# The product of state and C: both halves on GpSimd in a selective-scan recurrence

**Trace summary.** One profiled execution on the slowest core, in us unless ns is written; L12 is line 12 of the kernel. 1 busy time (PEld: TensorE's weight loads), 2 busy tenths in 40 slices (PEclk: granted clock), 3 DMA queues, 4 the chain that ended last, 5 costly groups with the idle time before them and its releaser, 6 DMA issues.

```text
span 841.4 us, 10451 instructions
## 1 busy us (share of the span) xinstructions
PE 676.4 (80%) x3440; PEld 441.4 (52%) x3441; DVE 553.2 (66%) x934; ACT 343.8 (41%) x458; POOL 135.4 (16%) x100
## 2 busy tenths in 40 slices
PE   1453676686769999994989999999753999999993
PEld 1111232233558888884444344343442888888871
DVE  3479999996996565655656666762446565666534
ACT  1254443434433333430505444445022665566630
POOL 0811122221770000000000000000002222222110
PEclk9866989877869999996959999999855999999996
DMA  4100000000200111102000000000911931111104
GB/s 90 38 0 0 0 0 0 0 0 1 75 25 27 50 37 37 50 1 100 1 0 1 2 1 1 2 1 1 309 51 32 333 123 37 37 36 33 31 19 157
DMA packets 32187, 36.59 MB, mean 43 GB/s; under 512 B 6762, under 2 KB 28509, under 8 KB 32157
## 3 DMA queue, kind: packets, MB, share of 16 engines
q1 hardware_dynamic: 29948, 30.16, 11.2%
q0 software_dynamic: 2208, 6.03, 2.4%
HBM read 31.08 MB, written 5.11 MB: 43 GB/s over the span
## 4 chain that ended last, share of the span: by engine, by line
PE 70%; DVE 16%; issue 8%; DMA 2%; ACT 2%; SPq 1%; POOL 1%; DVEq 0%; ACTq 0%; POOLq 0%
PE ps L712 10%; PE ps L1545 10%; PE ps L1530 8%; PE ps L997 8%; PE ps L1021 6%; PE ps L724 6%; PE ps L394 4%; PE ps L1042 4%; PE ps L1539 2%; DVE arena_high L324 2%; DMA posT<-in_fside_BxSx 2%; PE ps L985 2%; DVE arena L269 2%; DVE xn L179 1%; PE ps L1053 1%
## 5 line engine op out<-in xcount | busy, mean ns | idle before, releaser
L997 PE MATMUL ps<-arena 32*128 32x512 f32 x256 | 105.8, 718 | 1.1 <-DVE arena L1171 1.0
L394 PE MATMUL ps<-arena_high,ident 128*128 128x512 f32 x128 | 74.8, 715 | 38.0 <-DVE arena_high L329 38.0
L1171 DVE TENSOR_REDUCE arena<-ps 128x2 f32<-128x512 f32 x128 | 83.2, 688 | 29.4 <-PE ps L997 28.4
L712 PE MATMUL ps<-xr,gu_r 128*128 128x512 f32 x384 | 95.2, 405 | 7.2 <-DVE gu_r L638 3.9
L1635 DVE TENSOR_TENSOR up_r<-arena,up_r 128x1024 fp32r<-128x1024 f32 x46 | 56.3, 1226 | 65.3 <-ACT up_r L1587 65.3
L1127 ACT ACTIVATE arena_high<-ps 128x1024 f32<-128x1024 f32 x64 | 63.0, 1022 | 68.4 <-PE ps L1026 68.4
L1545 PE MATMUL ps<-arena,arena_high 128*128 x368 | 85.0, 385 | 1.9 <-ACT arena_high L1597 1.9
L712 PEld LDWEIGHTS ps<-xr,gu_r 128*128 128x128 f32 x384 | 74.0, 196 | 23.3 <-DVE gu_r L638 3.9
L1545 PEld LDWEIGHTS ps<-arena,arena_high 128*128 128x128 f32 x368 | 69.3, 193 | 11.1 <-issue 2.1
L1530 PE MATMUL ps<-up_r,xt_r 128*128 128x512 f32 x276 | 71.1, 407 | 3.0 <-DVE xt_r L1638 3.0
L184 POOL TENSOR_TENSOR rstd<-vareps,minushalf 128x8 f32<-128x8 f32 x4 | 8.5, 2134 | 392.4 <-DVE vareps L174 392.4
(11 more groups left out here) (281 smaller groups left out, 1043.9 us busy)
## 6 DMA issues: line engine op xcount, KB each, us to landing
arena<-in_L_ffn_w SPq DMA_DIRECT2D x16, 1024.0 KB, 7.9
arena<-in_L_ffn_Wg SPq DMA_DIRECT2D x8, 256.0 KB, 2.9
arena<-in_L_ffn_Wu SPq DMA_DIRECT2D x8, 256.0 KB, 3.5
arena<-in_L_ffn_Wd SPq DMA_DIRECT2D x8, 256.0 KB, 2.7
X<-in_x SPq DMA_DIRECT2D x1, 1024.0 KB, 6.5
xn_d<-xn SPq DMA_DIRECT2D x1, 1024.0 KB, 4.5
xn<-y_d SPq DMA_DIRECT2D x2, 512.0 KB, 4.4
xnT<-y_d SPq DMA_DIRECT2D x2, 512.0 KB, 6.3
```

The lines of the kernel that those rows point to most:

```text
L394: mm = nc.tensor.matmul(ps[:, 4 + 2 * e + th, :], ident[:, :], hC[:, e, th * 512:(th + 1) * 512], start=False, stop=False, skip_group_chec ...
L712: mm = nc.tensor.matmul(ps[:, 2 * f + g, :], gu_r[:, slot, wp, g, c, f * P:(f + 1) * P], xr[:, xp, c, th * 512:(th + 1) * 512], start=(c = ...
L997: nc.tensor.matmul(ps[:, ring_bank(n), :], group(qT, r)[:, un, q0:q0 + P], group(km, r)[:, un, b, 2 * jp:2 * jp + 2, :].rearrange("p j k - ...
L1171: v.tensor_reduce(out, ps[:, ring_bank(n), :].rearrange("p (j k) -> p j k", j=2), AX.X, ALU.max, negate=True).then_inc(T["ring"], 1)
```

**Starting point.**

| | before |
|---|---|
| median of 3 executions | 844.25 us (840.45 to 845.04) |
| the profiled execution | 843.19 us, span in the profile 841.4 us |
| PE busy | 676.4 us (80%) |
| DVE busy | 553.2 us (66%) |
| ACT busy | 343.8 us (41%) |
| POOL busy | 135.4 us (16%) |
| DVE scans L324, 32 of 128x1024 | 71.4 us, 2271 ns each, idle before them 0.0 us |
| POOL products L444, 16 of 128x1024 | 32.0 us, 1998 ns each |

**Reference program.**

```python
delta = softplus(einsum('er,brl->bel', dt_proj_w, dt_lo) + dt_proj_b)
A = -exp(A_log)
def step(state, xs):                       # over the tokens
    d_t, B_t, C_t, u_t = xs
    state = state * exp(d_t[..., None] * A) + (d_t * u_t)[..., None] * B_t[:, None, :]
    y_t = einsum('ben,bn->be', state, C_t)
    return (state, y_t)
y = y + D * u
y = y * silu(z)
x = x + tanh(g_xattn[0]) * y               # then experts, attention, experts
```

**Change tried.** GpSimd multiplies both halves of the state by C, from `c_sb`, one after the other; VectorE keeps the products with B and the scans. The scan of half 0 now waits for GpSimd's product of half 0 of the step before, as the scan of half 1 already does; the semaphore `hC0` starts at one, as `hC1` does, and TensorE's wait on it is shifted accordingly.

```diff
@@ VectorE, step @@
                 psB = ps[:, 0:2, :].rearrange("p k n -> p (k n)")
-                psC = ps[:, 2:4, :].rearrange("p k n -> p (k n)")
...
                     dve.wait_ge(S["dBu"], 2 * n + e + 1)
                     dve.wait_ge(S["dA"], 2 * n + e + 1)
-                    if e:
-                        dve.wait_ge(S["hC1"], n + 1)
+                    dve.wait_ge(S[f"hC{e}"], n + 1)
                     nc.vector.tensor_tensor_scan(h[:, e, :], dA[:, s, e, :], dBu[:, e, :], 0.0,
                                                  ALU.mult, ALU.add).then_inc(S["scan"], 1)
-                dve.wait_ge(S["C_sb"], n + 1)
-                dve.wait_ge(S["scan"], 4 + 2 * n + 1)
-                dve.wait_ge(S["Y"], 2 * n + 1)
-                nc.vector.tensor_tensor(hC[:, 0, :], h[:, 0, :], psC, ALU.mult).then_inc(S["hC0"], 1)
@@ TensorE, step @@
-                pe.wait_ge(S["hC0"], n + 1)
+                pe.wait_ge(S["hC0"], n + 2)
                 add_y(0)
@@ GpSimd, ssm_pool @@
+            pool.sem_inc(S["hC0"], 1)
             pool.sem_inc(S["hC1"], 1)
...
                     pool.wait_ge(S["C_sb"], n + 1)
-                    pool.wait_ge(S["scan"], 4 + 2 * n + 2)
-                    pool.wait_ge(S["Y"], 2 * n + 2)
-                    nc.gpsimd.tensor_tensor(hC[:, 1, :], h[:, 1, :], c_sb[:, s, :], ALU.mult).then_inc(S["hC1"], 1)
+                    for e in range(2):
+                        pool.wait_ge(S["scan"], 4 + 2 * n + e + 1)
+                        pool.wait_ge(S["Y"], 2 * n + e + 1)
+                        nc.gpsimd.tensor_tensor(hC[:, e, :], h[:, e, :], c_sb[:, s, :], ALU.mult).then_inc(S[f"hC{e}"], 1)
```

**Outcome.** Change in run time: +0.48%.

| | before | after |
|---|---|---|
| median of 20 executions | 844.04 us (840.45 to 846.46) | 848.59 us (844.79 to 853.29) |
| ratio after to before, 95% interval | | 1.0048, 1.0033 to 1.0063 |
| the profiled execution | 843.19 us, span 841.4 us | 848.87 us, span 847.1 us |

A forecast was written before the change was run, and what follows sets the result against it. VectorE was taken to bound the recurrence. Sixteen steps of about 8.5 us, 0.7 more each, cost 11 to 12 us, the later last product about 1: 844 + 13 = 857 us, 8 in 10 within 846 to 867.

The forecast's parts named there:

- VectorE's work bounds the recurrence: Recurrence before: VectorE's product with C, products with B and scans run back to back, steps repeating every 7.76 us, sixteen times.
- the change takes 1.16 us of it out of each step: VectorE in each recurrence step: 1.16 us less work, while GpSimd gets 2.00 us more; 18 us gained if nothing else happened.
- the 6.6 forecast for that case: Recurrence step if scans share with GpSimd freely: 6.6 us, time 826 us; chance of a faster kernel 0.15.
- a scan beside a GpSimd product: Recurrence: a scan should wait like the early two-SBUF-input VectorE operation, 3.24 us instead of 1.28, 1.96 more.
- the failed step: Size of the new recurrence step: 2.00 + 2.00 + 4.46 or about 8.5 us, 0.7 more than before.
- the order within a step: Recurrence: GpSimd's first product waits out the second scan, its second follows at about 2.0 us, the next scan waits until 4.0.
- Its alternative: Recurrence: the scan gets ahead, the second scan waits for GpSimd's product; step nearer 9 us, time about 863 us.
- the forecast of 11 to 12 us for the recurrence: Recurrence: sixteen steps, each 0.7 us longer than before, cost 11 to 12 us together.
- one microsecond for the later last product: End of the recurrence: GpSimd's last product comes later and costs about 1 us.

**Why the prediction was wrong in size and right in mechanism.**

The main cause, shown: with both operands of the scan in SBUF, VectorE's scans and GpSimd's products exclude each other, so that a step of the recurrence became a queue of two scans and two products, 8.07 us, where before VectorE's own work of 7.76 us set it. Fifteen such queues at 0.31 us more are 4.7 us (the first step has no product to wait for); 4.5 us were measured. In the two profiled executions the stretch from the first product with B to the end of the last scan took 123.1 us before and 127.9 after, 4.8 more. That the whole time grew by so nearly the same is in part luck: in these executions, 5.7 us apart, the changed kernel was 1.0 us later ahead of this stretch, 1.8 us faster behind it up to the multiplication of y by silu(z), and 1.8 us slower after that. With every wait inside the loop kept, and the scans' second operand read from PSUM instead of SBUF (TensorE's adds for half 1 going to other banks to make room), the step fell to 6.76 us, and the change was worth 17.7 us (829.9 us against 847.64 us for the kernel before with the same operand). A second buffer for the state, which takes away the wait of a scan for the product just before it, left the step at 8.07 us and the time at 849.44 us, so that wait is not the cause.

Point by point:

- The prediction held that VectorE's work bounds the recurrence and that the change takes 1.16 us of it out of each step: right in kind, somewhat too much in size. With the exclusion taken away the step was 6.76 us, 1.0 us under the old one, against the 6.6 forecast for that case.
- It held that a scan beside a GpSimd product behaves like an early VectorE operation with two SBUF inputs that took 3.24 us instead of 1.28: right. In the changed kernel a scan issued beside a product takes 3.59 us instead of 2.26, and a product issued beside a scan 3.81 us instead of 2.00. The Trainium skill ("SBUF — State Buffer", section "Summary: rules for kernel authors") says that when a VectorE operation has two SBUF inputs and a GpSimd operation reads SBUF, the second one to issue fully blocks until the first finishes. The trace agrees, 3.59 being 1.33 of waiting and the 2.26 of a scan, but for the early hand-over in the failed step below.
- It had the order within a step as product 0 after scan 1, product 1 right behind it, then the next scan: right. Its alternative, the scan getting ahead of the second product at about 9 us a step, was not seen; the one step of 9.21 us came from waits for TensorE and ScalarE.
- The step that failed is the size of the new step, "2.00 + 2.00 + 4.46 or about 8.5 us". Its terms were lengths of records (the intervals that the profile counts as an operation), and the records of operations that queued for each other here overlap at each hand-over. From end to end the four took 1.78, 1.96, 2.15 and 2.18 us, 8.07 in all. The 0.4 us between 8.46 and 8.07 is small against the step, but the excess over the old 7.76 is only a difference: it came out as 0.31 instead of 0.74, and the forecast of 11 to 12 us for the recurrence (over sixteen steps, where fifteen queue) was over twice the 4.7 or 4.8 that it came to. The rows of before held the warning twice: the three VectorE records of a step add up to 7.99 us (1.19 + 2.34 + 4.46), and the step was 7.76; and the early operation of 3.24 us (33.72 to 36.96) ended only 1.09 us after the GpSimd product that it met (33.33 to 35.87), though it takes 1.28 by itself. The old step was taken by spacing and the new one by lengths, and their difference was the answer.
- With half of the product of half 0 left out, the step was 7.17 us and the time 834.14 us; a sum by ends had given 7.1 and 834, a sum by lengths 7.46 and 839 to 840. So it is the sizing by lengths that failed.
- It added one microsecond for the later last product. The product did end later, 3.74 us after the last scan where it had been 2.16, but no loss came of it: in the profiled executions the stretch from the end of the last scan to the multiplication of y by silu(z) was 7.6 us before and 5.8 us after. TensorE's last adds took 6.44 us before and 3.94 us after:

```profile
199.33 6.44 PE L394 MATMUL ps<-arena_high,ident 128*128 128x512 f32 x8 [3.62 <-DVE arena_high L329]
```
```profile
205.76 3.94 PE L387 MATMUL ps<-arena_high,ident 128*128 128x512 f32 x8 [1.30 <-POOL arena_high L439]
```

  The granted clock over these stretches was 0.57 and 1.00, so mostly the lower level (1.2 GHz) before and the upper (2.4 GHz) after; TensorE came to the first stretch after 3.62 us of idle, to the second after 1.30. It is one execution of each: VectorE waited 6.5 us for these adds before and 5.8 us after, but 7.3 us in the run with two buffers for the state. That the change itself improved the clock there is not shown.

**What to carry to other kernels.**

Before work is moved from VectorE to GpSimd, count for each VectorE operation that can lie beside it how many of its operands are in SBUF: products with one operand in PSUM shared freely with GpSimd here (1.19 us beside a GpSimd product of 2.00), scans with two SBUF operands did not (3.59 us instead of 2.26), and then what bounds is the sum of both engines' conflicting operations, not the longer of the two. When a change replaces one bound by another and the answer is their small difference, size both by the spacing of ends in a steady step, never one by spacing and the other by record lengths. And try the operand before the schedule: with one of the scans' inputs in PSUM the changed kernel took 829.9 us instead of 848.59, with a second buffer for the state 849.44 us. The first of these runs left the products with B out of the scans, so it shows what the operand costs; a kernel that writes these products to PSUM and computes the same was not tried.

**What the runs showed of the hardware.**

The wait for the other engine is inside the record, not before it. The scans of the changed kernel show 0.0 us of idle before them, and GpSimd's busy time rose from 135.4 to 186.1 us: 32 us of that are the 16 added products, and the rest is waiting, for the 32 products took 83.2 us where 32 of 2.00 would be 64. A busy VectorE was in part a waiting one too: 17.9 of its 554.4 us are the stretching of the scans. The sign to look for is one kind of operation with more than one duration: scans of 2258 ns at least and 3592 at most in the changed kernel, where those of before lay between 2261 and 2285.

A scan runs at the same rate with its second operand in PSUM (2272 ns median in both cases). And a waiting operation is under way before the record of the one that it waits for is over: in the changed kernel the product of half 0 ended 1.78 us after the end of the scan's record although it takes 2.00 us alone, an estimated 0.2 us of overlap; for a scan behind a product it is 2.15 against 2.26, some 0.1 us.
